# Scores of both heads together, straight from the projections, in a transformer and mixture-of-experts kernel

### What does this kernel compute?

```python
def layer(x, ...):                               # 2 layers; batch 4, 1024 positions, width 128
    xl = ln(x, ln1_g, ln1_b)
    q, k, v = xl @ wq + bq, xl @ wk + bk, xl @ wv + bv     # 2 heads of 64
    q, k = rotary(q), rotary(k)
    q = q / math.sqrt(64)
    probs = softmax(einsum('bqhd,bkhd->bhqk', q, k))
    x = x + einsum('bhqk,bkhd->bqhd', probs, v) @ wo
    hid = ln(x, ln2_g, ln2_b) @ w1 + b1                    # 512 wide
    return x + (hid * sigmoid(1.702 * hid)) @ w2
x = layernorm(x + layers(x))
x = layernorm(x + moe(x))     # 16 experts of width 64, the top 4 of each token, and a shared one
```

### Which lines change?

All scores are formed from the two parts as the projections leave them, both heads in turn on rows 0 to 63 and 64 to 127; the stacking DMAs and their buffers go. A step's scores wait for both exponentials of the step before. VectorE takes the two maxima of a step one after the other, at odd units. ScalarE takes the next step's two exponentials at odd units: the first after both copies, the second after the stage C work and the copy of the attention row. VectorE, not ScalarE, rounds the projections. The multiplication with v moves from even to odd units. The core of the diff, with lines that only rename buffers left out:

```diff
 def t_fill(n, u, half):
-    return BLOCK_FILLS * n + 2 * u + half + (u + 1) // 2 - (1 if (n, u) > (0, 0) else 0)
+    return BLOCK_FILLS * n + 5 * (u // 2) + 2 * (u % 2) + half - (1 if (n, u // 2) > (0, 0) else 0)
 def o_fill(n, t):
-    return ... else BLOCK_FILLS * n + 5 * (t + 1) + 1
+    return ... else BLOCK_FILLS * n + 5 * (t + 1) + 3
...
-            def stack(n, par, i):
...
-                for h in range(HEADS):
-                    for low in range(2):
...
-                        sp.dma_start(dst.bitcast(F32), src.bitcast(F32)).then_inc(stacked[i], 16)
...
-            def direct_scores(t):
+            def scores(n, par, t):
                 if t == 0:
-                    pe.wait_ge(lo_done, 3)
-                else:
-                    pe.wait_ge(exp_done, 2 * t)
+                    pe.wait_ge(lo_done, QK * n + 3)
+                if t == TILES // 2:
+                    pe.wait_ge(lo_done, QK * (n + 1))
+                after(pe, exp_done, UNITS * n + HEADS * t)
                 for kh in range(2):
                     for ql, kl in ((0, 0), (1, 0), (0, 1)):
                         for h in range(HEADS):
                             rows = slice(h * DH, (h + 1) * DH)
-                            last = nc.tensor.matmul(sc[h][:, kh * HALF:(kh + 1) * HALF], xl2r[rows, ql, t * P:(t + 1) * P],
-                                                    parts[kh][rows, kl, :], start=(ql, kl) == (0, 0), stop=kl == 1)
+                            last = nc.tensor.matmul(sc[h][:, kh * HALF:(kh + 1) * HALF], qk[par][0][rows, ql, t * P:(t + 1) * P],
+                                                    qk[par][1][rows, kl, kh * HALF:(kh + 1) * HALF], start=(ql, kl) == (0, 0), stop=kl == 1)
                             if kh == 1 and kl == 1:
                                 last.then_inc(scores_ready, 1)
-            def scores(n, par, u):
...
-                for low in range(2):
-                    for kh in range(2):
-                        last = nc.tensor.matmul(sc[h][:, kh * HALF:(kh + 1) * HALF], qst[par][h][:, low, qt * P:(qt + 1) * P],
-                                                kst[par][h][:, kh * HALF:(kh + 1) * HALF], start=low == 0, stop=low == 1)
...
# TensorE, each unit
+                    if u % 2 == 1 and u + 1 < UNITS:
+                        scores(n, par, u // 2 + 1)
+                    elif u % 2 == 1 and has_a:
+                        scores(n + 1, 1 - par, 0)
                     transpose_probs(n, u, 0)
                     transpose_probs(n, u, 1)
...
-                    elif u + 2 < UNITS:
-                        scores(n, par, u + 2)
...
-                    if u >= 2 and u % 2 == 0:
+                    if u >= 3 and u % 2 == 1:
                         attend(n, par, u // 2 - 1)
...
# ScalarE, each unit
-                    if u >= 3 and u % 2 == 1:
-                        copy_attention(n, u // 2 - 1)
...
                     copy_probs(n, u, 0)
...
-                    if u + 1 < UNITS:
-                        exps(n, par, u + 1)
...
-                        round_hi(n + 1, u - A_QKV - 1)
                     copy_probs(n, u, 1)
+                    if u % 2 == 1:
+                        exps_ahead(n, par, u + 1, has_a)
...
+                    if u >= 3 and u % 2 == 1:
+                        copy_attention(n, u // 2 - 1)
...
+                    if u % 2 == 1:
+                        exps_ahead(n, par, u + 2, has_a)
...
# VectorE, each unit
+                    if u % 2 == 1:
+                        maxes_ahead(n, u + 1, has_a)
+                        maxes_ahead(n, u + 2, has_a)
...
                             qk_out(n + 1, u - A_QKV - 1)
+                            round_hi(n + 1, u - A_QKV - 1)
...
-                    if u + 2 < UNITS:
-                        maxes(n, u + 2)
...
```

More of the change, by code:

```diff
@@ L68 @@
 ROUTES = 8
-DIRECT = 4
 PV_TILES = BLOCKS * TILES
@@ L75, in t_fill @@
 def t_fill(n, u, half):
-    return BLOCK_FILLS * n + 2 * u + half + (u + 1) // 2 - (1 if (n, u) > (0, 0) else 0)
+    return BLOCK_FILLS * n + 5 * (u // 2) + 2 * (u % 2) + half - (1 if (n, u // 2) > (0, 0) else 0)
 def o_fill(n, t):
-    return BLOCK_FILLS * BLOCKS - 1 if n * TILES + t == PV_TILES - 1 else BLOCK_FILLS * n + 5 * (t + 1) + 1
+    return BLOCK_FILLS * BLOCKS - 1 if n * TILES + t == PV_TILES - 1 else BLOCK_FILLS * n + 5 * (t + 1) + 3
 def program(nc, x_in, a_w, wo_w, c_w, tables, ident_in, iota_in, moe_w13, moe_w2, moe_w2s, gate_wt, gate_b, out):
@@ L110, in program @@
         qkf = [sb(f"qkf{i}", [P, HALF]) for i in range(2)]
-        parts = [sb(f"parts{i}", [P, 2, HALF], F32R) for i in range(2)]
-        qst = [[sb(f"qst{p}{h}", [P, 2, SEQ], F32R) for h in range(HEADS)] for p in range(2)]
-        kst = [[sb(f"kst{p}{h}", [P, SEQ], F32R) for h in range(HEADS)] for p in range(2)]
+        xlow = [sb(f"xlow{i}", [P, HALF], F32R) for i in range(2)]
+        qk = [[sb(f"qk{p}{i}", [P, 2, SEQ], F32R) for i in range(2)] for p in range(2)]
+        w13x = [sb(f"w13x{i}", [P, SEQ], F32R) for i in range(2)]
         v = [sb(f"v{p}", [P, TILES, D]) for p in range(2)]
@@ L125, in program @@
         w1r = sb("w1r", [P, 2, HID], F32R)
-        zeros = kst[1][0][:, 0:HALF]
+        zeros = xlow[0][:]
         hb = [sb(f"hb{i}", [P, HALF]) for i in range(2)]
@@ L156, in program @@
         zt = w13[0][:, 0:MT].rearrange("p (t f) -> p t f", t=HT)
[L158 to L161, removed]
+        whi, wlo = ([*(qk[0][i][:, k, j * 2 * P:(j + 1) * 2 * P] for i in range(2) for j in range(PAIRS // 2)),
+                     w13x[k][:, 0:2 * P]] for k in range(2))
+        xhi = [w13x[i][:, HALF:SEQ] for i in range(2)]
+        xlo = [xlow[i][:] for i in range(2)]
         sc = [ctx.enter_context(nc.psum_tensor(f"sc{h}", [P, SEQ], F32)) for h in range(HEADS)]
@@ L177, in program @@
         proj_filled, proj_drained, hi_done, lo_done = sem("proj_filled"), sem("proj_drained"), sem("hi_done"), sem("lo_done")
-        stacked = [sem(f"stacked{i}") for i in range(QK)]
         scores_ready, max_done, exp_done = sem("scores_ready"), sem("max_done"), sem("exp_done")
@@ L206, in after, with qk_part @@
                 eng.wait_ge(s, value)
[L208 to L224, removed]
+        def qk_part(par, i, low):
+            return qk[par][1 - i // 2][:, low, i % 2 * HALF:(i % 2 + 1) * HALF]
         def xcols(n, tile, tiles):
@@ L230, in abank @@
         def abank(n, i):
-            return (mab, mcb, tb, ob)[i % 4] if n == 0 else mab
+            return (mab, mcb, tb, ob, tb, ob, mab, mcb)[i] if n == 0 else mab
         def pvbank(fill):
@@ L258, in _ @@
             sp.dma_start(x[:, TILES * D:2 * TILES * D], x_v[1]).then_inc(x_loaded[1], 16)
-            def stack(n, par, i):
-                cols = slice(i % 2 * HALF, (i % 2 + 1) * HALF)
-                sp.wait_ge(lo_done, QK * n + i + 1)
-                after(sp, scores_ready, UNITS * (n - 1))
-                for h in range(HEADS):
-                    for low in range(2):
-                        src, to = parts_of(n, i)[h * DH:(h + 1) * DH], slice(low * DH, (low + 1) * DH)
-                        if i < 2:
-                            src, dst = src[:, low, :], kst[par][h][to, cols]
-                        else:
-                            dst = qst[par][h][to, :, cols]
-                        sp.dma_start(dst.bitcast(F32), src.bitcast(F32)).then_inc(stacked[i], 16)
             def spread_weights(g):
@@ L294, in store @@
                 sp.dma_start(out_v[g // 2, g % 2], res[g % 2][:]).then_inc(out_stored[g % 2], 16)
-            for i in range(QK):
-                stack(0, 0, i)
             for b in range(2, BATCH):
@@ L312, in _ @@
                     sp.dma_start(wo[:], wo_w[layer - 1]).then_inc(wo_loaded, 16)
-                if n + 1 < BLOCKS:
-                    for i in range(QK):
-                        stack(n + 1, (n + 1) % 2, i)
                 if n % BATCH == BATCH - 2 and layer < LAYERS:
@@ L345, in _, with warm_up @@
         def _(pe):
-            def warm_up(count):
+            def warm_up(count, bank=None):
+                bank = sc[0][:, 0:HALF] if bank is None else bank
                 for _ in range(count):
-                    nc.tensor.matmul(mcb[:], zeros[:, 0:P], zeros[:], start=True, stop=True)
-            def direct_scores(t):
+                    nc.tensor.matmul(bank, zeros[:, 0:P], zeros[:], start=True, stop=True)
+            def scores(n, par, t):
                 if t == 0:
-                    pe.wait_ge(lo_done, 3)
-                else:
-                    pe.wait_ge(exp_done, 2 * t)
+                    pe.wait_ge(lo_done, QK * n + 3)
+                if t == TILES // 2:
+                    pe.wait_ge(lo_done, QK * (n + 1))
+                after(pe, exp_done, UNITS * n + HEADS * t)
                 for kh in range(2):
@@ L360, in direct_scores @@
                             rows = slice(h * DH, (h + 1) * DH)
```

(97 more changed lines are left out.)

### Where does the old version spend its time?

How to read it: one execution, slowest core, us unless ns; L and a number is a source line. 1 busy time by engine, 2 the same in 40 slices (tenths; PEclk the granted TensorE clock), 3 DMA queues, 4 the chain that set the end, 5 groups by cost and what they waited for, 6 DMA issues and landing times.

```text
span 772.2 us, 15832 instructions
## 1 busy us (share of the span) xinstructions
PE 740.8 (96%) x6036; PEld 620.8 (80%) x6036; DVE 525.5 (68%) x1297; ACT 498.6 (65%) x958; POOL 72.5 (9%) x134
## 2 busy tenths in 40 slices
PE   7899999999999999999999999989999999999996
PEld 4677778877887887788788878868777898888885
DVE  5466666586657667666766766587559868877676
ACT  2477687779758776976768597759735554444432
POOL 1000100100010010000101000011001111111001
PEclk8999999999999999999999999999999999999999
DMA  4907004301600240061024005300052353345550
GB/s 147 264 4 165 1 1 91 74 2 32 147 2 2 62 104 4 22 143 30 3 55 110 2 2 127 120 15 14 1 112 50 77 139 74 99 108 124 125 126 27
DMA packets 29499, 54.14 MB, mean 70 GB/s; under 512 B 4208, under 2 KB 5104, under 8 KB 29424
## 3 DMA queue, kind: packets, MB, share of 16 engines
q1 hardware_dynamic: 29424, 53.13, 28.4%
HBM read 25.59 MB, written 2.36 MB: 36 GB/s over the span
## 4 chain that ended last, share of the span: by engine, by line
PE 80%; DVE 7%; ACT 7%; issue 3%; DMA 1%; SPq 0%; POOL 0%; DVEq 0%; POOLq 0%; ACTq 0%
PE sc L377 13%; PE sc L534 10%; PE mcb L460 8%; PE ob L389 7%; PE tb L400 7%; PE tb L389 7%; PE ob L400 6%; PE mcb L454 5%; PE ob L559 3%; PE mab L421 3%; PE tb L559 3%; ACT prob L605 3%; PE mcb L442 2%; PE mab L425 1%; DVE pt L956 1%
## 5 line engine op out<-in xcount | busy, mean ns | idle before, releaser
L765 DVE TENSOR_REDUCE nmax<-sc 128x1 f32<-128x1024 f32 x128 | 155.9, 1219 | 126.1 <-PE sc L377 118.8
L605 ACT ACTIVATE prob<-sc,nmax 128x1024 f32<-128x1024 f32 x128 | 144.5, 1129 | 16.9 <-DVE nmax L765 16.9
L377 PE MATMUL sc<-kst,qst 128*128 128x512 f32 x496 | 146.3, 417 | 0.0
L597 ACT COPY pt<-ob 128x512 f32<-128x512 f32 x128 | 76.1, 594 | 63.3 <-PE ob L389 62.7
L377 PEld LDWEIGHTS sc<-kst,qst 128*128 128x128 f32 x496 | 84.6, 191 | 11.0
L389 PE MATMUL ob<-ident,prob 128*128 128x128 f32 x512 | 80.3, 280 | 8.5 <-ACT att L611 4.7
L389 PE MATMUL tb<-ident,prob 128*128 128x128 f32 x512 | 80.5, 280 | 6.0 <-ACT prob L605 3.0
L597 ACT COPY pt<-tb 128x512 f32<-128x512 f32 x128 | 75.9, 593 | 15.2 <-PE tb L389 15.2
L534 PE MATMUL sc<-kst,qst 128*128 128x512 f32 x256 | 85.1, 413 | 0.0
L389 PEld LDWEIGHTS ob<-ident,prob 128*128 128x128 f32 x512 | 57.5, 142 | 21.6 <-ACT prob L605 8.0
L389 PEld LDWEIGHTS tb<-ident,prob 128*128 128x128 f32 x512 | 57.0, 141 | 19.2 <-ACT prob L605 8.7
(11 more groups left out here) (135 smaller groups left out, 1177.0 us busy)
## 6 DMA issues: line engine op xcount, KB each, us to landing
qst<-parts SPq DMA_DIRECT2D x56, 256.0 KB, 4.7
kst<-parts SPq DMA_DIRECT2D x64, 128.0 KB, 2.3
wb<-wrow SPq DMA_DIRECT2D x32, 256.0 KB, 4.8
prob<-wrow SPq DMA_DIRECT2D x32, 256.0 KB, 6.8
xn<-x_in SPq DMA_DIRECT2D x8, 256.0 KB, 6.7
out<-pt SPq DMA_DIRECT2D x7, 256.0 KB, 7.4
x<-x_in SPq DMA_DIRECT2D x3, 512.0 KB, 6.2
cw<-c_w SPq DMA_DIRECT2D x2, 515.0 KB, 5.0
```

What stands on the lines that cost most here:

```text
L377: last = nc.tensor.matmul(sc[h][:, kh * HALF:(kh + 1) * HALF], qst[par][h][:, low, qt * P:(qt + 1) * P], kst[par][h][:, kh * HALF:(kh + 1) ...
L597: nc.scalar.copy(ptile(n, u // HEADS)[:, h, 4 * fill:4 * fill + 4, :], pvbank(k)[:].rearrange("p (k c) -> p k c", c=P)).then_inc(pv_draine ...
L605: nc.scalar.activation(prob[h][:], sc[h][:], ACT.Exp, bias=nmax[:, u % 4:u % 4 + 1], accum_out=rowsum[:, par, u:u + 1]).then_inc(exp_done, 1)
L765: nc.vector.tensor_reduce(nmax[:, u % 4:u % 4 + 1], sc[h][:], AX.X, ALU.max, negate=True).then_inc(max_done, 1)
```

### What were the times without the change?

| what | value |
|---|---|
| median of 3 runs | 772.76 us (771.78 to 774.11) |
| the profiled execution: its time, its span | 774.03 us, 772.2 us |
| busy TensorE / its weight loads / VectorE / ScalarE | 96% / 80% / 68% / 65% |
| granted TensorE clock, mean | 0.99 |
| VectorE idle before maxima, for scores of L377 | 118.8 us |
| busy share of the DMA queue that stacks and loads | 28.4% of 16 engines' span |

### What was expected?

The prediction took TensorE to bound the attention stage. Saving 21 us on score matmuls, less 1 to 2 us for new waits, gave a net of about 20 us and 753 us, between 738 and 769 us.

### Did it help?

New time over old: 1.1296, so slower.

The kernel after took 872.38 us (870.21 to 873.70) against 773.41 us before: a ratio of 1.1296, 95% interval 1.1269 to 1.1324. It is 99 us slower. Its profiled execution has a span of 868.4 us, against 772.2 us.

What follows compares the result with a forecast made beforehand.

Steps and rivals of the forecast that it cites:

- TensorE bounds the attention stage: Attention stage: TensorE busy for 96% of the span, and nearly every wait of VectorE and ScalarE ends with it.
- the term for new waits: Attention steps: ScalarE almost full beside hidden-layer work, second exponential behind the attention row; 1 to 2 us taken back.
- VectorE's 68% of busy time as room: VectorE, 68% busy, was said to have room for the roundings moved from ScalarE.
- 32 roundings: Projections: ScalarE loses 32 roundings of about 0.5 us each, which go to VectorE.
- the refill of both heads' banks fits into a step: Score banks, refilled together after both exponentials: a loop of about 5.2 us plus handovers fits a step of about 8.4 us.
- The gain of the score form: Score matmuls, twelve over 64 rows: 0.34 us saved in each of 62 steps, 21 us, all on the path.
- the entry into the 64-row layout: TensorE at a step's scores: switching row layout costs about 0.10 us, taken off the 0.44 us saved.
- The named way to the other side: Scores wait for ScalarE's late second exponential: TensorE idles 0.6 us more per step, 37 us, ending near 789 us; slower: 0.14.
- the stacking DMAs were worth nothing: Stacking DMAs vanish; no wait of TensorE ended with them, so nothing was counted.

### Why was the prediction wrong: VectorE's program order, not its load?

The main cause: VectorE's two maxima of a step were put at the head of the odd units, ahead of evacuations, splits and normalisations that TensorE waits for in the same unit. VectorE works in program order, so this work stands behind a wait for the scores and 2.4 us of maxima. With the two maxima put back late in the unit, and nothing else changed, the kernel took 795.5 us instead of 872.4 us. With nothing but this move made to the kernel before (its one maximum of a unit put at the unit's head), it took 941.9 us in a single run instead of 771.7 us. The Trainium skill says it in "PSUM — Partial Sum Buffer", section "Engine vs sequencer instructions": "ScalarE/VectorE/GpSimdE queues are strict FIFO". The trace agrees: a bank filled a unit earlier was not emptied until the maxima were through, with VectorE idle for 7.06 us ahead of them.

Step by step:

- That TensorE bounds the attention stage was right, and it is why the waits cost time. Its idling rose from 31.4 to 107.0 us of the span, and behind the waits the clock fell: one stretch behind 2.08 us of idling had a granted clock of 0.58. With the maxima late, the same 6287 TensorE instructions were busy for 738.3 us instead of 761.4 us.
- The step that failed is the term for new waits. The prediction took back "1 to 2 us for new waits"; it looked for them at the refill of the banks and in ScalarE's order, read VectorE's 68% of busy time as room, and did not follow the new order of VectorE's queue unit by unit. The move of the two maxima to the head cost 77 us, and a second place in the same queue, the maxima of unit 3 behind the sums and the normalisation of unit 2, another 12.6 us (795.5 to 782.9 us). The load of VectorE hardly changed (525.5 to 535.7 us busy). Its 32 roundings took 0.43 us each there, after 0.62 us on ScalarE, where the prediction had about 0.5 us.
- That the refill of both heads' banks fits into a step (5.2 us of loop against 8.4 us) was not contradicted. With the maxima late, and those of unit 3 moved on into unit 2, the joint refill stayed and the kernel was 1.6% slower than before.
- The gain of the score form was mis-sized: 0.34 us in each of 62 steps, 21 us. In whole steps with the same work, no waits and a clock of 1.00, the kernel with both places in the queue mended gained between -0.06 us (7.05 to 7.11 us) and 0.45 us (7.97 to 7.52 us) over the kernel before. The prediction had compared the scores alone up to the next start, two groups of four (2 x 1.01 us) with one of twelve (1.58 us), and that measure shifts with what stands around a group. Replacing the twelve by one group of eight full-height matmuls a step, which mix the two heads, with the order kept, took 786.7 us instead of 782.9 us. In place that group takes 1.83 us; of the 0.25 us between it and the twelve, 0.09 us goes at the entry into the 64-row layout (the prediction had counted about 0.10 us for this) and 0.06 us behind it. In the Trainium skill, "TensorEngine Tiling (Array Packing)", section "Key Properties", it says that changing the tiling mode drains TensorE; the 0.09 us at the entry agrees in kind, the size is this trace's.
- The named way to the other side was ScalarE's second exponential, to end near 789 us. It is not the cause: with that exponential right behind the first, the kernel took 877.7 us instead of 872.4 us, and with late maxima 825.5 us instead of 795.5 us. The order of ScalarE helps.
- That the stacking DMAs were worth nothing rests on the trace before, in which no wait of TensorE ended with a DMA; no run took them out alone.

What stays open: with both places in VectorE's queue mended, the kernel was still slower than before, 782.9 us and a ratio of 1.0164 (1.0143 to 1.0186). By the profiles TensorE is busy 5.6 us less there (735.2 against 740.8) and idle 13.7 us more (45.1 against 31.4). In its trace unit 5's maxima begin at 307.02 us, behind a split and a normalisation, though TensorE had gone on from the scores at 304.64 us, and waits for att (11.0 us) and prob (5.9 us) remain. That a block of two maxima is simply harder to place in one queue than two single ones is a guess from this; it wasn't tried. Nor was the change tried with the roundings back on ScalarE, or with the multiplication with v back in even units.

### What carries over to other kernels?

Where engines work in program order, a new place for an operation that waits is a change to everything behind it: for each unit, list what the bottleneck engine needs from that queue in the same unit, and keep it ahead of the wait. A low busy share is no room if the queue stands blocked at a semaphore. Price a new matmul form over a whole step with the same work, at the same clock, and not by the time of its group up to the next start.

### What did the runs show that was not expected?

Moving one reduction of 1.2 us from late in the unit to its head cost the kernel before 170 us, 22%: VectorE's idling ahead of the maxima rose from 126.1 to 314.6 us while its busy time stayed (525.5 and 525.0 us). TensorE's idling rose by 115 us (31.4 to 146.7), and its busy time from 740.8 to 793.4 us with the same 6036 instructions, 53 us more, at a mean granted clock of 0.952 after 0.99. An estimate from these means and the spans: (1 - 0.952) x 940.1 = 45 us of full speed were lost to the clock, after (1 - 0.99) x 772.2 = 8 us, so at most about 37 of the 53 us. Short waits of 2 us, repeated, thus cost up to a third again in clock of what they cost in idling. What the rest of the 53 us is was not followed up.
